# Spread routing logits, early row sends, plain result sends and a final stage on three engines in a one-core transformer block

## The edit

- The transposes and logits of the first 24 tiles (three batches) become turn steps in the turn bank, one per unit of the plan, in groups 1 and 2 of the last batch; before, they went through the row banks at the end of group 2 and the start of group 3. Sigmoid, ranks, weights, positions and row copies move forward with them.
- The dispatches of the first 4 tiles (8 indirect DMAs) are issued by GpSimd at four units of the last group.
- The sends of results no longer add: the shared expert's output stays in SBUF, its store to DRAM, the zeroing of the second half and the waits on both are gone.
- At the end GpSimd adds the rank 0 results to the shared output and multiplies by the gate, VectorE adds rank 1, takes the maximum and scales half of a chunk, ScalarE scales the other half, and VectorE adds x. The factor 0.1 cancels against the maximum, with the small constant scaled to 1e-5.

```diff
-ZERO_ROWS = 8
-ZERO_AT = [(0, u, 0) for u in (2, 5, 8, 10)]
...
-ROUTE_AT = {(2, 8): [("h2T", 0), ("h2T", 1)], (2, 9): [("h2T", 2), ("logit", 0), ("logit", 1)],
-            (2, 10): [("h2T", 3), ("logit", 2)], (2, 11): [("h2T", 4), ("logit", 3)],
-            (3, 0): [("h2T", 5), ("logit", 4), ("copy", 0)], (3, 1): [("logit", 5), ("score",), ("copy", 1), ("fetch weights",)],
-            (3, 2): [("sigmoid",), ("copy", 2)], (3, 3): [("rank", 0), ("dest",)], (3, 4): [("rank", 1)],
-            (3, 5): [("weigh",)], (3, 8): [("count",), ("place",)], (3, 9): [("copy", 3)], (3, 10): [("copy", 4)],
-            (3, 11): [("copy", 5)]}
-
-SIDE_TIMES = {"max": (0.1, 0.2, 0), "maxstat": (0, 0, 0.2), "evac": (0, 0.5, 0), "norm": (0.5, 0, 0.6), "q": (0.9, 1, 0),
+SEND_AT = {(3, u, 3): n for n, u in enumerate((5, 6, 7, 9))}
+ROUTE_AT = {(2, 7): [("sigmoid",)], (2, 8): [("rank", 0)], (2, 9): [("rank", 1)], (2, 10): [("weigh",)],
+            (2, 11): [("copy", 0)], (3, 0): [("copy", 1), ("fetch weights",), ("count",), ("place",)], (3, 1): [("dest",)],
+            (3, 3): [("copy", 2)], (3, 4): [("copy", 3)], (3, 5): [("copy", 4)], (3, 7): [("copy", 5)], (3, 9): [("clear",)]}
...
+TURN_STEPS = ("max", "norm", "prep", "post", "h2T", "logit")
...
+    if last:
+        for c in range(EARLY_CHUNKS):
+            ready = [("exp", 1 + c // 4, 0, 0)] + ([("rows2", c % 2, 4)] if c >= 2 * (B - 2) else [])
+            queue += [(ready, ("h2T", c)), ([("h2T", c)], ("logit", c))]
...
+                for r in range(2):
+                    sp.dma_start(routed[:, r, 4 * c:4 * c + 4, :], res[:, r, 4 * c:4 * c + 4, :])\
+                      .then_inc(results_loaded[c], 16)
...
+            def rstd2(c):
+
+                pool.wait_ge(var2_done, 2 * (B - 1) + c + 1)
+                pool.tensor_tensor(rs2[:, c, :], rs2[:, c, :], mhalf[:, :], ALU.pow).then_inc(last_rstd, 1)
+
+            def dispatch(c):
+
+                for n in range(4 * c, 4 * c + 4):
+                    if n >= len(SEND_AT):
+                        dispatch_tile(n)
+
+            def dispatch_tile(n):
+
+                c = n // 4
+                if n == 0:
+                    pool.wait_ge(prefilled, 16 * PREFILLS)
+                pool.wait_ge(dest_made, (1, 1, 1, 1, 1, 2, 3, 3)[c])
+                pool.wait_ge(positions_done, 1 if c < EARLY_CHUNKS else 2)
+                pool.wait_ge(h2rows_done, c + 1)
+                for n0, n1, rows in ROW_AREAS:
+                    if n0 <= n < n1:
+                        for r in range(2):
+                            pool.indirect_dma_start(routed_dram,
+                                                    bass.IndirectOffsetOnAxis(ap=row_at[:, r, n:n + 1], axis=0),
+                                                    rows[:, n - n0, r, :], None).then_inc(rows_sent, 16)
...
+                        if last and s[1:] in SEND_AT:
+                            dispatch_tile(SEND_AT[s[1:]])
...
-                        slot_out[:, k, t, :], None, bounds_check=2 * B * T - 1, oob_is_err=False, compute_op=ALU.add)\
+                        slot_out[:, k, t, :], None, bounds_check=2 * B * T - 1, oob_is_err=False)\
...
-            pool.wait_ge(acc_stored, 16 * NC)
             slot_tiles(pool, send)
 
 
-            pool.wait_ge(gate_scaled, 1)
-            for m in range(NC):
-                pool.wait_ge(summed, m + 1)
-                pool.tensor_tensor(fin[:, m, :, :], acc[:, 4 * m:4 * m + 4, :],
-                                   gate_tenth[:, m // 2:m // 2 + 1, :].broadcast_to([P, 4, D]), ALU.mult)\
-                    .then_inc(gated, 1)
+            for m in range(NC + 1):
+                if m < NC:
+                    pool.wait_ge(results_loaded[m], 32)
+                    a = acc[:, 4 * m:4 * m + 4, :]
+                    pool.tensor_tensor(a, a, routed[:, 0, 4 * m:4 * m + 4, :], ALU.add).then_inc(rank0_added, 1)
+                if m >= 1:
+                    n = m - 1
+                    pool.wait_ge(summed, n + 1)
+                    pool.tensor_tensor(fin[:, n, :, :], acc[:, 4 * n:4 * n + 4, :],
+                                       gates[:, 1, n // 2:n // 2 + 1, :].broadcast_to([P, 4, D]), ALU.mult)\
+                        .then_inc(gated, 1)
...
-                act.wait_ge(shared_copied, c + 1)
-                act.dma_start(res[:, 0, 4 * c:4 * c + 4, :], acc[:, 4 * c:4 * c + 4, :]).then_inc(acc_stored, 16)
...
+            for m in range(NC):
+                act.wait_ge(inverted, m + 1)
+                act.wait_ge(gated, m + 1)
+                for t in range(2, 4):
+                    ins = act.activation(fin[:, m, t, :], fin[:, m, t, :], ACT.Copy, scale=amax_inv[:, m % 2, t:t + 1])
+                ins.then_inc(scaled, 1)
...
-            def turn_h2(c):
-                bank = ps[c % 2] if c < EARLY_CHUNKS else ps[7]
-                if c == 0:
-                    pe.wait_ge(row_free, NR * NG * B)
+            def turn_h2(c, t=None):
+                bank = turn_bank
                 if c < 2 * (B - 1):
                     pe.wait_ge(rows2_done, c + 1)
+                    pe.wait_ge(turn_free, t)
                 else:
                     pe.wait_ge(last_rows2_done, c - 2 * (B - 1) + 1)
-                if 2 <= c < EARLY_CHUNKS:
-                    pe.wait_ge(h2_done, c - 1)
-                elif c >= EARLY_CHUNKS:
                     pe.wait_ge(turn_free, BATCH_TURNS + 4)
-                    pe.wait_ge(h2_done, c)
+                    pe.wait_ge(h2_done, c - EARLY_CHUNKS)
                 for n in range(4):
                     m = tr(bank[:, P * n:P * n + P], xn2[:, 4 * c + n, :], ident[:, :])
-                m.then_inc(h2_filled, 1)
-
-            def logits(c):
-
-                g = int(c >= EARLY_CHUNKS)
-                bank, at = ((ps[2], 0), (ps[7], E * GROUPS[1][0]))[g]
+                m.then_inc(turn_filled if t is not None else h2_filled, 1)
...
-                    dve.wait_ge(results_loaded[m], 32)
+                    dve.wait_ge(rank0_added, m + 1)
                     sums = acc[:, 4 * m:4 * m + 4, :]
-                    dve.tensor_tensor(sums, sums, second[:, 4 * m:4 * m + 4, :], ALU.add).then_inc(summed, 1)
+                    dve.tensor_tensor(sums, sums, routed[:, 1, 4 * m:4 * m + 4, :], ALU.add).then_inc(summed, 1)
                     dve.wait_ge(summed, m + 1)
-                    dve.tensor_reduce(amax[:, cc, :], acc[:, 4 * m:4 * m + 4, :], AX.X, ALU.max,
-                                      apply_absolute_value=True).then_inc(fin_step, 1)
+                    dve.tensor_reduce(amax[:, cc, :], sums, AX.X, ALU.max, apply_absolute_value=True)\
+                        .then_inc(fin_step, 1)
                     dve.wait_ge(fin_step, 2 * m + 1)
-                    dve.tensor_scalar(amax[:, cc, :], amax[:, cc, :], 0.1, 1e-6, ALU.mult, ALU.add).then_inc(fin_step, 1)
+                    dve.tensor_tensor(amax[:, cc, :], amax[:, cc, :], tiny[:, :], ALU.add).then_inc(fin_step, 1)
+                    dve.wait_ge(fin_step, 2 * m + 2)
+                    if m >= 2:
+                        dve.wait_ge(scaled, m - 1)
+                    dve.reciprocal(amax_inv[:, cc, :], amax[:, cc, :]).then_inc(inverted, 1)
                 if m >= 1:
-                    cc = (m - 1) % 2
+                    n, cc = m - 1, (m - 1) % 2
                     dve.wait_ge(gated, m)
-                    dve.wait_ge(inverted, m)
-                    for t in range(4):
-                        n = 4 * (m - 1) + t
-                        ins = dve.scalar_tensor_tensor(out=fin[:, m - 1, t, :], in0=fin[:, m - 1, t, :],
-                                                       scalar=amax_inv[:, cc, t:t + 1], in1=x_sb[:, n, :],
-                                                       op0=ALU.mult, op1=ALU.add)
-                    ins.then_inc(fin_done, 1)
-                if m < NC:
-                    dve.wait_ge(fin_step, 2 * m + 2)
-                    dve.reciprocal(amax_inv[:, m % 2, :], amax[:, m % 2, :]).then_inc(inverted, 1)
+                    dve.tensor_tensor(fin[:, n, 0:2, :], fin[:, n, 0:2, :],
+                                      amax_inv[:, cc, 0:2].unsqueeze(2).broadcast_to([P, 2, D]), ALU.mult)\
+                        .then_inc(scaled_here, 1)
+                    dve.wait_ge(scaled_here, m)
+                    dve.wait_ge(scaled, m)
+                    dve.tensor_tensor(fin[:, n, :, :], fin[:, n, :, :], x_sb[:, 4 * n:4 * n + 4, :], ALU.add)\
+                        .then_inc(fin_done, 1)
```

More of the change, by code:

```diff
@@ L105 @@
 LAG = 2
-ROUTE_AT = {(2, 8): [("h2T", 0), ("h2T", 1)], (2, 9): [("h2T", 2), ("logit", 0), ("logit", 1)],
-            (2, 10): [("h2T", 3), ("logit", 2)], (2, 11): [("h2T", 4), ("logit", 3)],
-            (3, 0): [("h2T", 5), ("logit", 4), ("copy", 0)], (3, 1): [("logit", 5), ("score",), ("copy", 1), ("fetch weights",)],
-            (3, 2): [("sigmoid",), ("copy", 2)], (3, 3): [("rank", 0), ("dest",)], (3, 4): [("rank", 1)],
```

(98 more changed lines are left out.)

## The program it belongs to

```python
h = _layernorm(x) * (1 + ca) + sa
x = x + ga * attention(h)                      # causal, 16 heads of 8
h = _layernorm(x) * (1 + cb) + sb
scores = sigmoid(h @ gate_w + bias)            # 8 experts
top_scores, top_idx = top_k(scores, 2)         # normed to sum 1 -> w
combined = sum_e 0.1 * w[e] * (gelu(h @ up_w[e] + up_b[e]) @ down_w[e] + down_b[e])
shared = 0.1 * (gelu(h @ sw_up + sb_up) @ sw_down + sb_down)
out = shared + combined
x = x + gb * out / (max(abs(out)) + 1e-6)
```

## The kernel as it stood

| | us |
|---|---|
| median of 3 runs | 903.99 (898.95 to 906.68) |
| the profiled execution's own time | 906.19 |
| its span in the trace | 904.4 |
| TensorE busy | 781.0 (86%) |
| VectorE busy | 565.9 (63%) |
| ScalarE busy | 470.7 (52%) |
| GpSimd busy | 407.2 (45%) |

### One profiled run, no edit

How to read it: one execution, slowest core, us unless ns; L and a number is a source line. 1 busy time by engine, 2 the same in 40 slices (tenths; PEclk the granted TensorE clock), 3 DMA queues, 4 the chain that set the end, 5 groups by cost and what they waited for, 6 DMA issues and landing times. The chain is left out here.

```text
span 904.4 us, 17768 instructions
## 1 busy us (share of the span) xinstructions
PE 781.0 (86%) x5402; PEld 462.4 (51%) x5402; DVE 565.9 (63%) x1271; ACT 470.7 (52%) x962; POOL 407.2 (45%) x495
## 2 busy tenths in 40 slices
PE   4639999999899997899999999997998399999910
PEld 4413444444344443345454544543777399999910
DVE  3269877777877795677787797567350044444438
ACT  0300766656766664567756666664543255555500
POOL 2200243221252354234434463214777378888853
PEclk9955799989999999699999999989999699999965
DMA  5161422443213443111453400042223235455446
GB/s 107 41 172 48 135 65 74 141 121 100 82 55 91 142 134 94 44 55 55 127 143 107 121 26 3 2 117 109 71 75 95 65 48 72 65 70 67 62 102 177
DMA packets 104531, 78.63 MB, mean 87 GB/s; under 512 B 11849, under 2 KB 99666, under 8 KB 102018
## 3 DMA queue, kind: packets, MB, share of 16 engines
q1 hardware_dynamic: 84546, 65.92, 26.0%
q0 software_dynamic: 13280, 8.48, 6.8%
q10 hardware_dynamic: 6624, 3.21, 1.4%
HBM read 36.88 MB, written 41.12 MB: 86 GB/s over the span
## 5 line engine op out<-in xcount | busy, mean ns | idle before, releaser
L1490 DVE TENSOR_REDUCE rowmax<-bank 128x1 f32<-128x512 f32 (+3 forms) x608 | 362.3, 656 | 113.0 <-PE bank L1171 76.6
L1029 ACT ACTIVATE probs<-bank 128x512 f32<-128x512 f32 (+1 forms) x608 | 300.9, 594 | 113.3 <-PE bank L1258 111.3
L1167 PE MATMUL bank<-QK 72*128 72x512 bf16 (+3 forms) x768 | 222.5, 350 | 18.6 <-DMA QK<-qk_parts 18.6
L1258 PE MATMUL bank<-QK 75*128 75x512 bf16 (+3 forms) x768 | 211.2, 338 | 21.0 <-ACT probs L1029 10.9
L1274 PE MATMUL bank<-probs,vg 128*32 128x512 f32 (+3 forms) x1536 | 150.8, 509 | 1.1 <-POOL probs L889 1.1
L889 POOL TENSOR_SCALAR_AFFINE_SELECT probs<-probs 128x512 f32<-128x512 f32 x128 | 81.0, 642 | 153.2 <-ACT probs L1029 143.0
L952 POOL DMA_INDIRECT routed_results<-QK x78 | 121.6, 1559 | 40.0 <-issue 40.0
L1167 PEld LDWEIGHTS bank<-QK 72*128 72x128 bf16 x768 | 68.8, 101 | 133.6 <-DVE rowmax L1490 59.3
L1258 PEld LDWEIGHTS bank<-QK 75*128 75x128 bf16 x768 | 72.4, 101 | 101.5 <-ACT probs L1029 62.4
L1171 PE MATMUL bank<-maskb,identb 128*128 128x128 bf16 (+2 forms) x352 | 91.2, 259 | 0.0
L852 POOL TENSOR_SCALAR gparts<-gmax 128x32 bf16<-128x32 f32 x16 | 4.7, 293 | 189.0 <-DVE gmax L1497 189.0
(11 more groups left out here) (188 smaller groups left out, 765.0 us busy)
## 6 DMA issues: line engine op xcount, KB each, us to landing
routed_rows<-empty_row SPq DMA_DIRECT2D x48, 390.0 KB, 4.3
QK<-qk_parts SPq DMA_DIRECT2D x96, 192.0 KB
qk_parts<-parts SPq DMA_DIRECT2D x16, 384.0 KB, 2.7
QK<-routed_rows SPq DMA_DIRECT2D x39, 130.0 KB, 2.3
routed_results<-empty_row SPq DMA_DIRECT2D x4, 512.0 KB, 6.3
v_all<-in_down_w SPq DMA_DIRECT2D x8, 256.0 KB, 4.9
probs<-in_up_w SPq DMA_DIRECT2D x1, 2048.0 KB, 7.8
routed_results<-y_all ACTq DMA_DIRECT2D x8, 256.0 KB, 2.5
```

The source lines that it names most:

```text
L1029: act.activation(pr4[:, u % PR, h:h + pack(w), 0:w], exp_bank[XBANK[nx][0]][:, 0:w * pack(w)].rearrange("p (h t) -> p h t", h=pack(w)), AC ...
L1167: m = mm(bank[:, w * n:w * n + w], QS4[0:KA, q % NG, h0 + n, P * i:P * i + P], KS4[0:KA, q % NG, h0 + n, c0:c0 + w], start=n == 0 or not d ...
L1258: m = mm(exp_bank[bank][:, w * n:w * n + w], KS4[0:KB, q, h + n, P * j:P * j + P], QS4[0:KB, q, h + n, t0:t0 + w], start=True, stop=True)
L1490: dve.tensor_reduce(rowmax[:, q % 2, h0:h0 + nh, i, c0 // CH], row_bank[RBANK[NR * (q % NG) + f][0]][:, 0:w * nh].rearrange("p (h s) -> p ...
```

## Timing with the edit

The kernel now needs 0.63% more time.

| | before | after |
|---|---|---|
| median of 20 runs, us | 907.13 (898.95 to 915.41) | 911.44 (905.79 to 919.31) |
| ratio after / before | | 1.0063 (95%: 1.0040 to 1.0087) |
| span of the profiled execution, us | 904.4 | 909.4 |
| GpSimd busy, us | 407.2 | 375.9 |

What follows compares the result with a forecast made beforehand. Between attention and slots GpSimd's 64 serial dispatches were taken as the bound; in the slot stage TensorE and GpSimd ran level. Sum: 904 - 10.1 - 1 - 4 - 1 = 888 us, range 879 to 897.

Steps and rivals of the forecast that it cites:

- The final stage, counted as nothing: After the sends: GpSimd's sixteen tensor operations take 20.2 of 33 us, VectorE gives up part of its 24.50; no gain counted.
- Eight dispatches moved into the last group, counted as 10.1 us on the path: Row dispatch after attention: eight of GpSimd's 64 dispatches, 1.26 us each, move into the last group; minus 10.1 us.
- TensorE's idle time of 15.8 us: Between shared expert and first slot: TensorE waits for GpSimd's dispatches; longer than 10.1 us, so that gain counts fully.
- A shorter low-clock stretch, counted as 1 us: Between attention and slots: a shorter TensorE pause may spare some of the 0.62 granted-clock time; 1 us counted.
- Plain sends, counted as 4 us: Slot stage: plain sends at 1.0 to 1.3 us instead of 1.55 let GpSimd keep up with TensorE; minus 4 us.
- Spreading the logits, counted as 1 us gained: Last batch's attention: transposes and logits leave group 2, 33 us with TensorE busy 31.98; spreading them may give 1 us.
- The road named as the strongest against the forecast: Middle groups 16 us longer, plain sends still 1.55 us, final stage 10 us longer: about 919 us.
- the middle groups wait: Last batch's attention: the turn bank makes the middle groups wait and lengthens them by 16 us.
- its third part: Slot stage: the plain send still takes 1.55 us.

## Looking back

### Why the prediction was wrong

The forecast was 888 us, 16 us below the 904 us of three runs; over 20 runs each, the kernel became 0.6% slower (911.44 against 907.13 us). The main cause is the final stage, which went from 33.0 to 43.3 us. The accumulating sends had added the rank 0 results in DRAM; the new stage needs an addition of its own for them, and gives it to GpSimd. But GpSimd's tensor operations and VectorE's additions and scalings in SBUF do not run at the same time, so the addition was paid on top of VectorE's work instead of beside it. With only the plain sends and the new final stage put into the kernel before, the time rose by 0.9% and the stage took 43.1 us; with only those taken out of the changed kernel, the stage was back at 32.9 us. With the rank 0 addition moved from GpSimd to VectorE the stage took 41.1 us: of the 10.3 us, 2.2 hang on GpSimd's doing that addition, and 8.1 stay with the new stage even so.

**The final stage, counted as nothing: the step that failed.** The prediction held 20.2 us of GpSimd against 33 us and let the two engines overlap. By the durations alone that would have held: GpSimd's two operations of a chunk take 2.52 us, and VectorE's six come to some 2.8 us, both below the 3.07 us of a chunk before. (The 2.8 us is an estimate from rows without a wait: 0.68 + 0.69 + 0.18 + 0.18 + 0.40 + 0.69, with the addition on four elements taken as long as the reciprocal on four.) The trace of the kernel before could have warned: an operation on four elements, with one tensor input, took VectorE 0.61 us there and ended with GpSimd's multiplication. The sums fit two engines that exclude each other. Before, GpSimd's 1.26 us and VectorE's 0.66 + 1.13 us make 3.05 of the 3.07 us per chunk; after, 2 x 1.26 and 0.68 + 0.40 + 0.69 make 4.29, against a measured 4.17 (the rows of one engine overlap by 0.04 and 0.08 us). When the rank 0 addition went from GpSimd to VectorE, the chunk fell to 3.94 us although VectorE did more, and the scaling fell from 1.36 to 0.40 us; there VectorE's own seven operations (0.69 + 0.69 + 0.69 + 0.61 + 0.18 + 0.40 + 0.69 = 3.95) fill it.

The Trainium skill's page SBUF — State Buffer, section Who interferes with whom, states that a VectorE instruction with two SBUF inputs contends with a GpSimd instruction that reads SBUF, under an exclusive lock that makes the other one wait. The trace agrees: the scaling, with two inputs, takes 1.36 us beside GpSimd's addition, 0.40 us without. The same section of the Trainium skill says that a reduction does not contend on trn2. The trace agrees here too: the reduction of 512 elements takes 0.69 us while GpSimd's multiplication runs, about as long as VectorE's addition of 512 elements beside an idle GpSimd (0.68 us).

Of the 10.3 us, the longer chunks give the most: from VectorE's first operation of the stage to its last it is 32.5 us instead of 25.2 (+7.2). Another 1.4 us come first, since VectorE's first sum now waits for GpSimd's addition of 1.25 us (6.4 us after the last send instead of 5.0), and 1.7 us come last, between VectorE's end and the end of the program.

**Eight dispatches moved into the last group, counted as 10.1 us on the path: half wrong.** The dispatch stretch fell by 4.0 us only. GpSimd after attention in the kernel before (start, duration, operation, idle time before it):

```profile
622.81 2.49 POOL L817 TENSOR_TENSOR x_sb<-x_sb,obg 128x512 f32<-128x512 f32 x2 [2.56 <-DVE y_all L1681]
...
625.60 1.26 POOL L932 DMA_INDIRECT routed_rows<-QK,row_at  x1 [0.19 <-issue]
...
634.74 0.96 POOL L932 DMA_INDIRECT routed_rows<-QK,row_at  x1 [0.30 <-issue]
635.73 2.04 POOL L920 TENSOR_TENSOR rs<-rs,mhalf 128x4 f32<-128x4 f32 x2
637.95 1.03 POOL L932 DMA_INDIRECT routed_rows<-QK,row_at  x1 [0.18 <-issue]
```

The first eight dispatches stood in the time in which VectorE works out the last batch's variances. Behind them GpSimd raises these variances to the power -1/2 for the norm, in two small operations that found their inputs ready. With the eight gone, GpSimd reaches the powers early and waits 3.25 and 3.44 us, and the chain goes on 11.6 us after GpSimd's first operation (636.35 - 624.78); before, with eight dispatches and both powers done, it went on after 15.1 us (637.95 - 622.81). With the powers put behind the next eight dispatches the stretch fell by another 6.6 us, to 81.1. That is 10.5 us below the kernel before, about the forecast gain. So TensorE's idle time of 15.8 us was rightly read as a bound by GpSimd, but the chain was taken for solid work, and a part of it had covered a wait.

**A shorter low-clock stretch, counted as 1 us: not seen.** From the first slot's transpose to the first send the time is 11.1 us before and 11.0 after, although TensorE's pause ahead of it fell from 15.8 to 11.8 us. With the powers behind eight dispatches the pause was 5.3 us, and the slot stage still took 153.6 us, against 153.7 in the changed kernel.

**Plain sends, counted as 4 us: right in mechanism, a little smaller.** They take 0.98 us instead of 1.55, and the slot stage fell from 157.0 to 153.7 us, 3.3; with the accumulating sends and the old final stage put back it took 156.7. GpSimd's last send ends 4.6 us after TensorE's last matmul (7.7 before), where some 3 were expected. TensorE's pace did not change (140.1 us from the first slot's transpose to the last one's, before and after): a pair of sends now starts every 3.73 us, and GpSimd waits about 1.46 us for VectorE in each.

**Spreading the logits, counted as 1 us gained: with it the attention grew by 4.2 to 4.9 us.** Four traces with the spread logits show 94.3 to 95.0 us for groups 1 to 3 of the last batch, the two without show 90.1. The windows of the three groups before, and of the first and third after (length, busy time and instructions by engine, granted clock, DMA share, GB/s):

```profile
core 0: us, PE busy (x) PEld busy (x) DVE busy (x) ACT busy (x) POOL busy (x), PEclk, DMA share, GB/s
532.70:562.20 29.50, 29.23 (x225) 12.92 (x225) 23.81 (x45) 19.94 (x42) 14.90 (x21) 1.00 0.01 2
562.20:595.20 33.00, 32.09 (x248) 17.18 (x249) 17.75 (x34) 19.94 (x41) 6.94 (x15) 0.95 0.20 54
595.20:622.80 27.60, 23.97 (x181) 10.06 (x178) 23.95 (x47) 18.38 (x38) 6.10 (x10) 0.94 0.18 43
```

```profile
529.80:564.40 34.60, 34.37 (x276) 18.81 (x274) 28.00 (x55) 20.70 (x42) 14.88 (x21) 1.00 0.01 2
595.50:624.80 29.30, 25.10 (x172) 9.86 (x172) 13.04 (x32) 18.10 (x37) 14.79 (x19) 0.88 0.30 81
```

Group 1 grew from 29.5 to 34.6 us. There TensorE is busy 29.2 of 29.5 us before and 34.4 of 34.6 after, so its added transposes and logits (2.4 + 4.0 us of busy time) found no gap. Groups 2 and 3, where they had stood, together fell only from 60.6 to 60.4 us: TensorE's idle time went from 0.9 to 3.5 us in group 2 (33.0 and 31.1 us long) and from 3.6 to 4.2 in group 3, and the matmul that counts each expert's tokens now waits 1.3 to 2.5 us for VectorE's choice of experts. The early dispatches stand in group 3 too; TensorE's matmuls waited only 0.4 us for GpSimd's masking there, so they do not seem to be the reason. All this is read from the traces; no run took the spreading apart from the early dispatches.

**The road named as the strongest against the forecast** had GpSimd's additions lengthen the final stage by 10 us, which is what came (10.3), and the middle groups wait, which came at a third of the size; its third part, that plain sends stay at 1.55 us, did not come.

What stays open: why the end of the program takes 1.7 us more after VectorE's last operation. In the four traces with the new final stage SyncE's last wait for TensorE's queue is 1.8 us, in the two without it 0.2.

### What to carry to other kernels

Before work is added to GpSimd beside a busy VectorE, look in the trace for a small VectorE operation that ends when a GpSimd operation does: if there is one, the two engines may exclude each other, and the added operation can cost nearly its whole GpSimd time (here a chunk grew by 1.10 us for one of 1.26 us). An addition that a DMA does on the way is not free to take back: here it cost on GpSimd and on VectorE. When the idle time of an engine is booked as gain for shortening another engine's chain, walk that chain and ask which waits its first links were covering. Work moved into a stage without gaps lengthens it by most of its own time (here 5.1 us for 6.4 us of TensorE's work), and the stage that it left need not shrink by as much.

### What the hardware showed that was not expected

An indirect send that accumulates costs GpSimd 0.57 us more to issue than a plain one (1.55 against 0.98 us, the same sizes and bounds). An operation on four elements per partition took some 0.6 us of VectorE in nearly every chunk, and ended within a few hundredths of the end of GpSimd's multiplication. Scaling 256 elements went from 0.40 to 1.36 us beside GpSimd's addition, without any idle time being shown for VectorE: the blocked time counts as busy, so a busy engine was an engine that waited.
